# A two-layer graph network on one core: gathers without a bounds check, and a neutral row in each table

### What is the reference?

```python
# layer 0
x_src, x_dst = x[src], x[dst]
e = relu((x_dst - x_src) @ theta_w.T + theta_b + x_src @ phi_w.T + phi_b)
out = segment_max(e, dst, 50000); out = where(isfinite(out), out, 0.0)
x = layernorm(x + out)
# layer 1
loop_msg = ccorr(x, loop_rel) @ w_loop          # circular correlation along a row
msg = ccorr(x[src], edge_attr) @ w_in
h = segment_sum(msg, dst, 50000) * deg_isqrt + w_bias + loop_msg
h = tanh(batchnorm(h) * gamma + beta)           # statistics over all nodes
return layernorm(x + h)
# src, dst: dst = min(int(50000 * uniform ** 2), 49999), sorted
```

### What does the change do?

Each table gets one more row, number 25,088, that holds the neutral value (-3.38e38 or 0) and is written once in the first stage. Pointers of nodes without edges are set to that row by a minimum. All four gathers lose the bounds check, also those by source node, whose indices were all inside. The clears of the ring go, and the gathers of the first node stage wait for the slot's reader directly. ScalarE's steps follow at shorter lags there.

```diff
--- before.py
+++ after.py
-    max_rows = nc.dram_tensor("max_rows", (EP, D), F32, kind="Internal").ap()
-    agg_rows = nc.dram_tensor("agg_rows", (EP, D), F32, kind="Internal").ap()
+    max_rows = nc.dram_tensor("max_rows", (EP + 1, D), F32, kind="Internal").ap()
+    agg_rows = nc.dram_tensor("agg_rows", (EP + 1, D), F32, kind="Internal").ap()
...
+        neutral = sb("neutral", [1, 2, D])
...
@@ first block, scalar
+                act.wait_ge(neutral_set, 1)
+                for n, table in enumerate((max_rows, agg_rows)):
+                    act.dma_start(table[EP:EP + 1, :], neutral[:, n, :]).then_inc(neutral_stored, 16)
+                act.wait_ge(neutral_stored, 2 * 16)
@@ first block, gpsimd
+                nc.gpsimd.memset(neutral[:, 0, :], -HUGE)
+                nc.gpsimd.memset(neutral[:, 1, :], 0.0).then_inc(neutral_set, 1)
...
-        def gather(table, bound, dest, cols, w, done):
+        def gather(table, dest, cols, w, done):
 
             for j in range(J):
                 nc.gpsimd.indirect_dma_start(
                     out=dest[:, w.slot(4), j, :], out_offset=None, in_=table,
-                    in_offset=bass.IndirectOffsetOnAxis(ap=cols[:, w.t * J + j:w.t * J + j + 1], axis=0),
-                    bounds_check=bound, oob_is_err=False).then_inc(done[w.slot(4)], 16)
+                    in_offset=bass.IndirectOffsetOnAxis(ap=cols[:, w.t * J + j:w.t * J + j + 1], axis=0)
+                    ).then_inc(done[w.slot(4)], 16)
...
@@ the pointers: MISSING is 1 << 20, EP is 25088
-                link(v.tensor_tensor(out=ptr[:, :], in0=i_b, in1=i_c, op=ALU.bitwise_or))
+                link(v.tensor_tensor(out=i_b, in0=i_b, in1=i_c, op=ALU.bitwise_or))
+                link(v.tensor_scalar(out=ptr[:, :], in0=i_b, scalar1=float(EP), scalar2=None, op0=ALU.min))
...
@@ first node stage
-            no_edges = sb("no_edges", [P, J, D], at=mem)
...
-                b_max = nc.gpsimd.to_reg(EP - 1)
-
                 def gather_max(w):
-                    pool.wait_ge(p_clear, w.t + 1)
-                    gather(max_rows, b_max, mg, ptr, w, p_mg)
+                    need(pool, p_sum, w.t - 3)
+                    gather(max_rows, mg, ptr, w, p_mg)
...
-                act.wait_ge(phase_init, 2)
-
-                def clear(w):
-                    need(act, p_sum, w.t - 3)
-                    nc.scalar.activation(mg[:, w.slot(4), :, :], no_edges[:, :, :], ACT.Copy).then_inc(p_clear, 1)
-
...
-                pipelined(act, NT, [(0, clear), (2, copy_xt), (5, root), (6, normalise), (7, store_x1)])
+                pipelined(act, NT, [(0, copy_xt), (3, root), (4, normalise), (5, store_x1)])
...
-                v.memset(no_edges[:, :, :], -HUGE).then_inc(phase_init, 1)
...
@@ second node stage
                 def gather_agg(w):
                     need(pool, q_nrm, w.t - 3)
-                    if w.t < 4:
-                        pool.wait_ge(phase_init, 4 + w.t)
-                    gather(agg_rows, b_agg, ag, ptr, w, q_ag)
+                    gather(agg_rows, ag, ptr, w, q_ag)
...
-                for k in range(4):
-                    v.memset(ag[:, k, :, :], 0.0).then_inc(phase_init, 1)
```

More of the change, by code:

```diff
@@ L250, in gnn_kernel @@
         blank = sem("blank")
+        neutral_set = sem("neutral_set")
+        neutral_stored = sem("neutral_stored")
         edge_iota = sem("edge_iota")
@@ L585, in _ @@
                                allow_small_or_imprecise_dtypes=True).then_inc(a_iota, 1)
-                b_x = nc.gpsimd.to_reg(N - 1)
                 def gather_src(w):
                     need(pool, a_xt, (w.t - 3) * C)
-                    gather(x, b_x, xs, src_cols, w, a_src)
+                    gather(x, xs, src_cols, w, a_src)
                 unrolled(ET, [(0, gather_src)])
@@ L772, in moments @@
             return ins
-        p_clear = sem("p_clear")
         p_mg = ring_sems("p_mg")
@@ L973, in _ @@
             def _(pool):
-                b_x1 = nc.gpsimd.to_reg(N - 1)
                 def gather_nodes(w):
                     need(pool, b_xt, w.t - 3)
-                    gather(x1, b_x1, xs, src_cols, w, b_xs)
+                    gather(x1, xs, src_cols, w, b_xs)
                 def fold_edges(w):
@@ L1090, in _ @@
                 v.memset(zs[:, 1, :, TILE - 1:TILE], 0.0).then_inc(phase_init, 1)
-                dve.wait_ge(phase_init, 3)
+                dve.wait_ge(phase_init, 2)
                 dve.wait_ge(b_w, 1)
@@ L1179, in _ @@
             def _(pool):
-                b_agg = nc.gpsimd.to_reg(EP - 1)
                 def gather_agg(w):
                     need(pool, q_nrm, w.t - 3)
-                    if w.t < 4:
-                        pool.wait_ge(phase_init, 4 + w.t)
-                    gather(agg_rows, b_agg, ag, ptr, w, q_ag)
+                    gather(agg_rows, ag, ptr, w, q_ag)
                 unrolled(NT, [(0, gather_agg)])
@@ L1456, in _ @@
             def _(pool):
-                pool.wait_ge(phase_init, 3 + 4 + 1)
+                pool.wait_ge(phase_init, 2 + 1)
                 def rsqrt(w):
```

### Where does the old version spend its time?

How to read it: one execution, slowest core, us unless ns; L and a number is a source line. 1 busy time by engine, 2 the same in 40 slices (tenths; PEclk the granted TensorE clock), 3 DMA queues, 4 the chain that set the end, 5 groups by cost and what they waited for, 6 DMA issues and landing times. The chain is left out here.

```text
span 2243.8 us, 37106 instructions
## 1 busy us (share of the span) xinstructions
PE 1813.5 (81%) x9434; PEld 1389.9 (62%) x9434; DVE 1753.6 (78%) x4085; ACT 1289.0 (57%) x2259; POOL 1488.2 (66%) x1477
## 2 busy tenths in 40 slices
PE   3899978888888787799999988998998994555553
PEld 3677766767767675455555546777777773444443
DVE  4999996777777677588888876767766776888887
ACT  2565656777767676233333324444444445999998
POOL 4777737777777776787777737777777771333333
PEclk9999999999989988899999999999999996555555
DMA  2666665777767675566666637666656656999997
GB/s 83 190 208 205 209 217 184 237 225 218 222 204 214 193 215 175 182 205 205 202 199 207 202 134 237 224 216 210 206 198 204 203 175 231 402 402 399 400 403 307
DMA packets 196037, 513.43 MB, mean 229 GB/s; under 512 B 42430, under 2 KB 67036, under 8 KB 195994
## 3 DMA queue, kind: packets, MB, share of 16 engines
q1 hardware_dynamic: 84326, 232.38, 33.3%
q10 hardware_dynamic: 55220, 193.08, 21.9%
q0 software_dynamic: 56448, 87.51, 13.7%
HBM read 387.04 MB, written 192.50 MB: 258 GB/s over the span
## 5 line engine op out<-in xcount | busy, mean ns | idle before, releaser
L484 POOL DMA_INDIRECT mg<-max_rows,ptr x392 | 434.5, 1108 | 149.4 <-issue 115.8
L484 POOL DMA_INDIRECT ag<-agg_rows,ptr x392 | 394.0, 1005 | 147.9 <-issue 113.9
L841 PE MATMUL p_ps_a<-w_dst,p_xt_sb 128*128 128x256 f32 x1568 | 380.7, 399 | 69.8 <-ACT p_xt_sb L860 69.8
L841 PEld LDWEIGHTS p_ps_a<-w_dst,p_xt_sb 128*128 128x128 f32 x1568 | 305.9, 200 | 119.7 <-ACT p_xt_sb L860 66.9
L1220 PE MATMUL q_ps_h<-q_xt,w_h 128*128 128x512 f32 x1176 | 323.1, 410 | 59.5 <-DVE an L1301 58.7
L518 PE MATMUL ps_y<-ident,th 128*128 128x128 f32 (+1 forms) x784 | 189.6, 422 | 168.4 <-ACT th L1383 144.4
L518 PEld LDWEIGHTS ps_y<-ident,th 128*128 128x128 f32 (+1 forms) x784 | 151.6, 221 | 206.2 <-DVE r_res L1430 159.6
L1220 PEld LDWEIGHTS q_ps_h<-q_xt,w_h 128*128 128x128 f32 x1176 | 208.1, 191 | 107.8 <-issue 72.1
L484 POOL DMA_INDIRECT xs<-in_x,src_cols x196 | 220.4, 1124 | 59.7 <-issue 59.1
L484 POOL DMA_INDIRECT b_xs_sb<-x,src_cols x196 | 197.1, 1006 | 68.1 <-issue 48.5
L898 DVE TENSOR_TENSOR total<-mg,p_ps_a 128x1024 f32<-128x1024 f32 x98 | 119.2, 1216 | 150.7 <-DMA mg<-max_rows,ptr 134.0
(11 more groups left out here) (139 smaller groups left out, 3724.7 us busy)
## 6 DMA issues: line engine op xcount, KB each, us to landing
x_ring<-x SPq DMA_DIRECT2D x194, 512.0 KB, 6.6
p_x<-in_x SPq DMA_DIRECT2D x97, 512.0 KB, 4.5
x<-yo ACTq DMA_DIRECT2D x97, 512.0 KB
out<-r_yo ACTq DMA_DIRECT2D x97, 512.0 KB, 6.6
h_t<-hs ACTq DMA_DIRECT2D x73, 512.0 KB
ht<-h_t SPq DMA_DIRECT2D x73, 512.0 KB, 7.8
max_rows<-rows ACTq DMA_DIRECT2D x49, 512.0 KB, 2.9
agg_rows<-b_rows_sb ACTq DMA_DIRECT2D x49, 512.0 KB, 5.3
```

Of the source, the lines that this page charges most:

```text
L484: nc.gpsimd.indirect_dma_start(out=dest[:, w.slot(4), j, :], out_offset=None, in_=table, in_offset=bass.IndirectOffsetOnAxis(ap=cols[:, w. ...
L841: mm = nc.tensor.matmul(ps_a[0:n, w.slot(2), j, :], xt[:, w.slot(2), c, j * P:j * P + n], w_dst[:, c, :], start=(c == 0), stop=(c == C - 1))
```

### What were the times without the change?

| | us |
|---|---|
| median of three runs | 2242.7 (2242.17 to 2248.96) |
| the profiled execution, its own time | 2245.81 |
| its span in the profile | 2243.8 |
| busy: PE, DVE, POOL, ACT | 1813.5, 1753.6, 1488.2, 1289.0 |

### What happened to the run time?

Run time went up by 8.7%.

The changed kernel takes 2439.8 us (median of 4 runs, 2438.12 to 2441.71) against 2243.1 us (median of 4): 1.0868 times as long (95% interval 1.0854 to 1.0883), or 197 us more. The prediction was 2244 us with a range up to 2288 us. The profiled execution spans 2439.7 us.

A forecast was written before the change was run, and what follows sets the result against it. GpSimd issuing four gathers a tile was taken to bound both node stages; 2242.7 us less 3 us for the fill and clears at stage starts, plus 4 us for late transfers, gave 2244 us, range 2212 to 2288.

The forecast's parts named there:

- The step that failed: Node stages: fetching mostly one row should cost little, as 128 KB of it lands in 3.6 us, scattered rows in 3.5.
- The only term for late transfers: Allowance of 4 us in the sum for gathers and loads that land late.
- The added volume: Node stages: about 66 MB more fetched at 285 GB/s, about 1.2 us more DMA time a tile, not the bound.
- The clears: Node stages: ScalarE's ring clears, 1.06 us a tile, 103 us, lie off the path since ScalarE is busy 396 of 550 us.
- The 3 us forecast at the starts of the stages: Constant-tile fill and first clear before the first node stage, one clear of the second: about 1 us each, saved.
- The slower branch: Strongest slower case: one row fetched 65,000 times, DMA at 0.9, stretches first node stage's tile 0.5 us, 49 us; 2290 us.
- the 39 us: Most the two node stages would give back if a gather's issue time fell by 50 ns; time then 2205 us.

### Why was the prediction wrong?

**The main cause: one row of each table was fetched over and over, 65,000 times for the two together, and that is slow.** The nodes without edges, about two thirds of 50,000, all point to one 1 KB row per table. Their 66.7 MB took 551 us of the 16 DMA engines (859 us of the software queue after, 307 before), or 121 GB/s, which is 135 ns of one engine for each row. With the pointers spread over 512 rows the same 66.7 MB took 202 us (509 less 307), 331 GB/s or 50 ns a row, and the kernel took 2222.3 us instead of 2439.8; with eight rows, 2217.7 us, and on that same chip one row took 2453.6. With one row the DMA engines of the node stages are at 0.96 and 0.97 of their time, loads and gathers come late (a load of x into the first node stage lands after 12.3 us instead of 4.5), and the two stages take 91 and 95 us more.

**The step that failed** was the sentence that "128 KB of one row repeated lands in 3.6 us, as fast as 128 KB of scattered rows in 3.5", from which it was taken that one row costs little. The only term for late transfers was 4 us. The time to landing doesn't carry that: it is that of a single transfer of 128 KB, and the two landings belong to different queues. At the 121 GB/s measured, 128 KB takes 1.1 us (an estimate), and at 285 GB/s 0.5; both fit inside a landing of 3.6 us. That transfer came once a tile in a stage with a DMA share of 0.64; the node stages' one-row reads came to 0.34 MB a tile at 121 GB/s, 2.8 us of a 5.6 us tile that had 1.7 us free (share 0.70). At 121 GB/s the same sum gives 0.70 x 5.6 + 2.8 = 6.7 us a tile in the first node stage, and 660.8 / 98 = 6.7 were measured; in the second 0.63 x 5.2 + 2.8 = 6.1, against 6.4. (The 121 GB/s are of the same execution, so these sums only show that the DMA time adds up; that the one row is the cause is shown by spreading it.) The rate was needed, and a landing time gives only a bound on it.

**The added volume was sized rightly, and would have been nearly free at the rate assumed.** The prediction had 66 MB more (66.7 measured), 285 GB/s for it, and a share of about 0.9 and 0.85 in the node stages, "full, yet not the bound". With the pointers spread over 512 rows the share was 0.87 and 0.86 in the windows 350 to 890 and 1360 to 1830 us. With the bounds check put back over these spread rows, so that the added volume and the missing clears remain of the change, the kernel took 2242.6 us against 2243.6 before.

**The clears were off the path, as said.** ScalarE's 103 us of clearing went, and that kernel with spread rows and the check, which has no clears, takes the time of before. It has 66.7 MB more as well, so by itself it doesn't part the two; the trace of before does, where the gathers of the first node stage waited 3.3 us in all for a clear between 340 and 890 us. The 3 us forecast at the starts of the stages don't show beyond the scatter.

**The slower branch was named and undersized.** It had one row fetched 65,000 times (in fact two rows, 32,600 times each) stretching the first node stage by 0.5 us a tile, 49 us, and 2290 us. In truth both node stages stretched, by 91.4 / 98 = 0.93 and 95.2 / 98 = 0.97 us a tile. The branch should have priced both stages, as both fetch from one row.

**The bounds check had a price after all.** The prediction took a gather's issue time as unchanged, and put what a shorter one would give back at up to 39 us for 50 ns. The median gather fell from 1002 to 946 ns. In the changed kernel that didn't show, as DMA is the limit. With the rows spread over 512 it gave 20 us (2242.6 us with the check, 2222.3 without, on two chips whose medians for the kernel before are 2243.6 and 2244.2). In the second node stage the mean gather went from 1000 to 950 ns, which over 392 is 20 us, and the stage from 531.2 to 510.1 us. So GpSimd's gathers do pace this stage, as the prediction had it. In the first node stage the median fell as much but the mean only from 1093 to 1083 ns, as some gathers took up to 2.0 us, and the stage gained 3 us. The first edge stage lost 7 us (312.9 to 320.3). So the 39 us counted on a gain in both node stages and on no loss elsewhere.

**The 10 us in the first edge stage** weren't foreseen at all. With the bounds check taken out of the two edge stages of the kernel before, and nothing else changed, the kernel took 2251.2 us against 2244.2, and the first edge stage 322.6 us against 310.1. One gather in four now takes 1.94 us, and VectorE, which is busy nearly all the time there, needs 2.38 us instead of 2.14 for the eight comparisons of a tile. The Trainium skill, SBUF — State Buffer (Terms), says that the port pair that VectorE and GpSimd share is an exclusive lock, held for the whole instruction, and that the loser blocks. Longer instructions on both engines (0.95 to 1.94 us, 436 to 479 ns) fit that; the trace doesn't show the lock itself.

**What stays open.** Which part of the path one row overloads, the memory or something before it, no run here tells; only that eight adjacent rows relieve it. The Trainium skill, DMA: Bandwidth & Descriptors (Latency and other measured facts), reports halved rates where the partitions' rows lie a large power of two apart, and infers memory channels that coincide. No run here has such a pitch. Nor is it explained why the one-row kernel with the check back took 2476.1 us, 22 to 36 us above the one-row kernel without it (2453.6 and 2439.8); the chips differed too.

### What carries over to other kernels?

A dummy row that many descriptors point to is a hot spot: give it a few copies (eight were enough here) and spread the pointers by partition, and the volume is nearly free where the DMA engines have room. Take rates from a queue's busy share and bytes, not from the time to landing of one small transfer, in which a slow rate doesn't show. And where an instruction gets shorter, look at the stages that another engine bounds: a shorter gather helped where GpSimd set the pace, and the stage that VectorE bounds got slower with it.

### What did the runs show of the hardware?

- Reads of one 1 KB row in HBM, again and again, by the software queue: 121 GB/s, 135 ns of an engine a row; of 512 rows 331 GB/s, 50 ns; of eight adjacent rows 340 GB/s (22.7% of 2216.1 us is 503 us, and less 307 it is 196 us for 66.7 MB). These rates are the added bytes by the added queue time. The one-row figure moved between two measurements (859 and 888 us of queue time, 2439.8 and 2453.6 us) while the medians of the kernel before stayed within 2 us.
- A gather of 128 rows takes GpSimd 998 to 1002 ns with a bounds check and 946 to 949 without (medians). It is the same whether the rows are skipped (1002) or fetched (998 to 1002).
- Rows skipped by the bounds check move no bytes: 87.51 MB in the software queue with the skipping and 154.22 without, at the same count of packets, 56,448.
- A shorter gather can go with a slower stage: 5.7 to 6.0 us a tile in the first edge stage, with three gathers of 0.95 us and one of 1.94 in place of 1.00 to 1.34.
